# A decoder block on one core: the self-attention scores from two matmuls on stacked high and low parts instead of three on masked keys

## The chip, the core and the metric

The kernel runs on one core of a Trainium2 chip. Its engines each have a queue of their own: TensorE (PE, matrix products, with PEld for the loading of the stationary operand), VectorE (DVE), ScalarE (ACT), GpSimd (POOL) and SyncE (SP, here only an issuer of transfers). The metric is device time in microseconds (us) of the whole kernel; less is better.

## What is computed

A decoder layer with pre-normalisation on 8 batch rows of 128 tokens with 512 features: self-attention (32 query heads of 16 features, 8 key and value groups, rotary embedding, causal mask), cross-attention on a context (32 heads of 128, 8 groups), and a router that mixes 64 expert biases. The change lies in the scores of the first part:

```
q = (x @ Wq).reshape(b, t, 32, 16).transpose(0, 2, 1, 3)
k = (x @ Wk).reshape(b, t, 8, 16).transpose(0, 2, 1, 3)
q, k = _apply_rope(q, cos, sin), _apply_rope(k, cos, sin)
k_h = jnp.repeat(k, 4, axis=1)
scores = jnp.einsum('bhqd,bhkd->bhqk', q, k_h) / math.sqrt(16)
attn = softmax(where(causal, min, scores))
```

## The kernel before

Products that need more than one pass of TensorE's quick number format (fp32r) are made of two parts: an operand is rounded to a high part, and what is left is the low part; `product3` adds high by low, high by high and low by high in PSUM.

The program has a start (rows are normalised, weights are split into parts), the self stage (8 batch rows), the cross stage (8 groups of heads) and the router. Each engine's program is written out by hand, with semaphores between them; nothing is reordered, so the order of the calls in the code is the order on each queue.

The self stage is a loop over the rows `r`, and a row has eight slots `u`, `self_slot(r, u)`, each with four of the 32 heads. The chain of a slot is: TensorE transposes the probabilities of slot u (`transpose_probs`), ScalarE copies them out (`take_probsT`), TensorE multiplies them with the values (line 1321) and makes the scores of slot u + 2. Meanwhile, for slot u + 1, VectorE masks the scores and finds the maxima (`mask_scores`), ScalarE takes the four exponentials (behind its copy for slot u), VectorE inverts their sums (`invert_sums`), and GpSimd multiplies (`normalise`, two halves). The transposes of slot u + 1 wait for the second half.

The rest of a slot is work that fills TensorE: the cross keys and values of row r (`make_kx` in slots 0 and 1, `make_vx` in 4 to 6), and the queries, keys and values of row r + 1 (`make_q` in slot 2, `make_kv` in 3). `turn_kx` and `turn_q` transpose what comes of it, and ScalarE's `take_...` functions copy the banks out between the exponentials. Two banks are shared closely: bank 5 holds the transposed cross keys until `take_kxT` has copied them, and then `make_vx` writes there; bank 7 holds the queries, then their transposes, then the output of the attention (line 1335, in slot 7).

For the scores, the rotated queries are transposed once (four transposes, one bank for all heads), ScalarE and VectorE take the high part `qT_h` and the low part `qT_l`. The 128 rows of such a block are eight heads of 16 features. The keys are transposed once (`turn_k`), and GpSimd and VectorE multiply their high and low parts by a 0/1 matrix `rows` into `kTz_h` and `kTz_l` (128 x 1024 each), so that each of eight blocks of keys has only one group's 16 features. A slot's scores are then one `product3`, three matmuls of 512 columns:

```
j, g = u // 2, slice(4 * (u % 2), 4 * (u % 2) + 4)
product3(bank[u % 2][:], [(qT_h[:, j, :], qT_l[:, j, :], kTz_h[:, g, :], kTz_l[:, g, :])])
```

In the text, "the start of a slot" is the start of its probability transposes, and times "into a slot" count from there.

Of the kernel before, what the change touches and what calls it, by code (L numbers as in the profile page):

```python
# [33 lines left out]
VZ = 9 * SD  # L34
HALF_TOK = 4 * P


def decoder(nc, x, ctx, pos, mask, wq_s, wk_s, wv_s, wo_s, wq_x, wk_x, wv_x, wo_x,
            router_w, router_b, expert_b, c_ident, c_causal, c_rope_self, c_rope_cross, c_rows, out):
# [3 lines left out]
    with ExitStack() as whole:  # L43
# [51 lines left out]
        rows = one("rows", [P, NG])  # L95
# [17 lines left out]
        qT_h, qT_l = one("qT_h", [P, GH, P], F32R), one("qT_l", [P, GH, P], F32R)  # L113
        kT_h, kT_l = one("kT_h", [P, P], F32R), one("kT_l", [P, P])
        kTz_h, kTz_l = one("kTz_h", [P, NG, P], F32R), one("kTz_l", [P, NG, P], F32R)
# [35 lines left out]
        def three(name, shape, dt=F32):  # L151
# [34 lines left out]
        vz_zero, rest_zero = sem("vz_zero"), sem("rest_zero")  # L186
# [7 lines left out]
        qT_ps, qT_hs, qT_ls, kT_ps, kT_hs, kT_ls = (sem(n) for n in ("qT_ps", "qT_hs", "qT_ls", "kT_ps", "kT_hs",  # L194
                                                                     "kT_ls"))
        kTz_hs, kTz_ls = sem("kTz_hs"), sem("kTz_ls")
# [38 lines left out]

        BATCHES = [(0, 3), (3, 6), (6, 8)]
        MIX_BANK = [2, 3, 6, 2, 3, 6, 7, 0]

        def piece_at(slot):

            n = slot + LEAD
            return (0, n) if n < 8 else (1, n - 8)

# [4 lines left out]
        def as_read(t):  # L248
# [15 lines left out]
                  wo1[:, 0:2, :], wo1[:, 2:4, :]]  # L264

# [7 lines left out]
        def loaded(k):  # L273

            return places[k % len(places)].rearrange("p i n -> p (i n)").rearrange("p (c n) -> p c n",
                                                                                   c=weights1[k][3])
# [5 lines left out]
        def _(sp):  # L282
# [4 lines left out]
            for k, (_, _, sources, blocks) in enumerate(weights1):  # L287
# [3 lines left out]
                if k >= len(places):  # L291
                    wait_for_split(sp, k - len(places) + 1)
# [3 lines left out]
            wait_for_split(sp, len(places))  # L296
# [5 lines left out]

            wait_for_split(sp, len(places) + 2)
# [10 lines left out]

            for u in range(RING):
                cross_weights(0, u)
# [64 lines left out]
        def _(pool):  # L381
            for started in (qr_ready, kxr_ready, kTz_hs, prob_ready, q_ready, ring_l):
# [3 lines left out]
            pool.dma_start(rows[:], c_rows).then_inc(small_in, 16)  # L386
            pool.dma_start(causal[:], c_causal).then_inc(small_in, 16)
            nc.gpsimd.memset(vz[:], 0.0).then_inc(vz_zero, 1)
            pool.wait_ge(pos_ready, 1)
# [14 lines left out]
            def query_sum(r):  # L404

                pool.wait_ge(qab_done, ONE + r + 1)
                pool.wait_ge(qT_ps, ONE + r)
                by_group = "p (g j d) -> p g j d"
                nc.gpsimd.tensor_tensor(qr[:].rearrange("p (j g d) -> p g j d", j=GH, g=NG),
                                        qa[:].rearrange(by_group, g=NG, j=GH), qb[:].rearrange(by_group, g=NG, j=GH),  # L410
                                        ALU.add).then_inc(qr_ready, 1)

            def spread_keys_high(r):

                pool.wait_ge(kT_hs, ONE + r + 1)
                pool.wait_ge(s_ready, ONE + r * NU)
                nc.gpsimd.tensor_tensor(kTz_h[:], as_read(kT_h[:]).unsqueeze(1).to_broadcast([P, NG, P]),
                                        rows[:].unsqueeze(2).to_broadcast([P, NG, P]), ALU.mult).then_inc(kTz_hs, 1)
# [23 lines left out]
            pool.wait_ge(small_in, 48)  # L442
            query_sum(0)
            spread_keys_high(0)
# [71 lines left out]
        def _(act):  # L516
            for started in (v_hs, xnT_hs, cxT_hs, v_taken, v_ready, vx_ready, qT_hs, kT_hs, kxT_ready, exp_done, pT_ready,
                            at_ready, oT_hs, ring_h):
# [56 lines left out]
            def take_kT(r):  # L575
                act.wait_ge(kT_ps, ONE + r + 1)
                act.wait_ge(kTz_hs, ONE + r)
                nc.scalar.copy(kT_h[:], bank[6][:, 0:P]).then_inc(kT_hs, 1)

            def take_qT(r):  # L580
                act.wait_ge(qT_ps, ONE + r + 1)
                act.wait_ge(s_ready, ONE + r * NU)
                nc.scalar.copy(qT_h[:], bank[7][:].rearrange("p (j t) -> p j t", j=GH)).then_inc(qT_hs, 1)
# [22 lines left out]
            def self_slot(r, u, last):  # L606
                n = r * NU + u
                take_probsT(u % 2, n, r * NU + max(u - 1, 0), bank[2 + u % 2])
                if u == 6 and not last:
                    take_qT(r + 1)  # L610
# [18 lines left out]
                if u == 7 and not last:  # L629
                    place_v(r + 1)  # L630
# [10 lines left out]
            take_kT(0)  # L641
            spread_of(1, NB, NB)
            load_table(ACT.Exp)
            take_qT(0)
# [135 lines left out]
        def _(dve):  # L780
            for started in (v_ls, pT_ls, xn_ready, xnT_ls, cxT_ls, qab_done, kab_done, kr_ready, kxab_done, kT_ls,
                            kTz_ls, qT_ls,
# [813 lines left out]
```

## Time and profile before

| | |
|---|---|
| runs shown | 885.37 us, median of 3 (884.38 to 886.26) |
| span of the profiled execution | 883.6 us, first to last instruction |
| TensorE busy | 833.9 us (94%) of the span, loading of weights 684.7 us beside it |
| VectorE, ScalarE, GpSimd busy | 571.1, 432.0 and 395.8 us |
| start, until the second slot of row 0 | 40.98 us, TensorE busy 20.62 us, granted clock 0.79 |
| one middle row of the batch | 39.52 us, TensorE busy 38.69 us, granted clock 1.00 |
| cross stage and router (352.4 to the end) | 531.2 us |

The profiled execution's own time is not given beside the span; the median of the runs is 1.8 us above the span (885.37 - 883.6), which is what lies around it. Busy times add up instructions that overlap in the pipeline once, so a busy TensorE may still be one that is paced by others. In timelines a line has the start, the duration, the engine, the line of code, the operation with the tiles out<-in, and in brackets the idle time before it and who ended it.

### The profile page before, as it was taken

The page shows a single profiled execution, that of the slowest core. Times are in us where ns is not written, and L with a number is a line of the kernel's source. Part 1 is how long each engine was busy: PE and PEld are TensorE (multiplying, and loading weights), DVE is VectorE, ACT ScalarE, POOL GpSimd, SP SyncE. Part 2 cuts the span into 40 slices and gives each one's busy share as a digit, 9 for nine tenths or more (in the row PEclk, how much of TensorE's full clock was granted, in tenths as well). Part 3 has the DMA queues.
Part 4 walks back from the last instruction along what each step waited for, and adds up shares of the span by engine and source line. Part 5 has one row for each costly group of instructions (what it writes and reads, how often), then busy time and mean ns, then how long its engine had stood idle before and what let it go on. Part 6 is the DMA issues. An engine that isn't in the chain of part 4 may idle for free.

```text
span 883.6 us, 16647 instructions
## 1 busy us (share of the span) xinstructions
PE 833.9 (94%) x4440; PEld 684.7 (77%) x4440; DVE 571.1 (65%) x2002; ACT 432.0 (49%) x1443; POOL 395.8 (45%) x438
## 2 busy tenths in 40 slices
PE   4699999999999999899999999999999999999997
PEld 3487877878787867678888788888788888888773
DVE  5855454645555464777777667677576677677787
ACT  3655556555564577334444434444344444444642
POOL 6643433434443344465445455545355555554200
PEclk9699999999999999999999999999999999999998
DMA  9811101010101101430121211211211211200002
GB/s 313 206 31 42 47 12 59 0 59 0 59 24 36 47 1 49 132 107 29 35 83 37 85 36 36 83 36 30 79 36 36 83 36 46 73 14 7 8 1 95
DMA packets 49344, 49.21 MB, mean 56 GB/s; under 512 B 2672, under 2 KB 37632, under 8 KB 49296
## 3 DMA queue, kind: packets, MB, share of 16 engines
q1 hardware_dynamic: 48784, 47.56, 17.6%
q0 software_dynamic: 512, 1.14, 0.4%
q8 instruction: 15, 0.25, 0.1%
q14 instruction: 33, 0.27, 0.1%
HBM read 38.20 MB, written 10.49 MB: 55 GB/s over the span
## 4 chain that ended last, share of the span: by engine, by line
PE 72%; issue 14%; DVE 6%; POOL 3%; ACT 3%; DMA 0%; POOLq 0%; DVEq 0%; ACTq 0%
PE bank L1199 10%; PE bank L1201 10%; PE bank L1200 10%; PE bank L1482 6%; PE bank L1478 6%; PE bank L1479 6%; PE bank L1418 6%; PE bank L1207 5%; PE bank L1335 3%; POOL probs L400 3%; PE bank L1321 3%; PE bank L1511 2%; PE bank L1509 2%; PE bank L1508 2%; PE bank L1187 1%
## 5 line engine op out<-in xcount | busy, mean ns | idle before, releaser
L400 POOL TENSOR_TENSOR probs<-exps,rsums 128x256 f32<-128x256 f32 x256 | 162.8, 649 | 199.2 <-DVE rsums L826 198.3
L541 ACT ACTIVATE exps<-neg_scores,neg_max 128x128 f32<-128x128 f32 x512 | 199.3, 393 | 12.9 <-DVE neg_max L818 12.9
L1199 PE MATMUL bank<-xn2T_l,wq_h 128*128 128x512 f32 x256 | 106.2, 415 | 1.5 <-DVE X L902 0.8
L736 ACT CAST pT_h<-bank 128x512 fp32r<-128x512 f32 x64 | 37.4, 585 | 137.1 <-PE bank L1207 137.1
L1201 PE MATMUL bank<-xn2T_h,wq_l 128*128 128x512 f32 x256 | 101.2, 395 | 0.0
L1478 PE MATMUL bank<-wo_l,oT_h 128*128 128x512 f32 x256 | 100.6, 393 | 0.3 <-issue 0.3
L1200 PE MATMUL bank<-xn2T_h,wq_h 128*128 128x512 f32 x256 | 100.8, 394 | 0.0
L1479 PE MATMUL bank<-wo_h,oT_h 128*128 128x512 f32 x256 | 99.8, 390 | 0.0
L740 ACT CAST oT_h<-bank 128x512 fp32r<-128x512 f32 x64 | 37.5, 587 | 122.7 <-PE bank L1511 122.7
L541 ACT ACTIVATION_READ_ACCUMULATOR exps<-neg_scores,neg_max 128x1 f32 x512 | 97.2, 190 | 0.0
L474 POOL TENSOR_TENSOR Q<-ra,rb 128x512 f32<-128x512 f32 x64 | 83.9, 1311 | 18.1 <-DVE rb L1014 18.1
L826 DVE RECIPROCAL rsums<-sums 128x2 f32<-128x2 f32 x256 | 35.1, 160 | 83.2 <-ACT exps L541 80.5
L550 ACT COPY probsT<-bank 128x512 f32<-128x512 f32 x64 | 37.6, 587 | 103.5 <-PE bank L1207 103.3
L1207 PEld LDWEIGHTS bank<-ident,probs 128*128 128x128 f32 x512 | 62.6, 141 | 31.8 <-issue 11.2
L818 DVE CUSTOM_DVE_ANT_0 neg_scores<-bank,causal 128x128 f32<-128x128 f32 x256 | 59.2, 287 | 43.0 <-PE bank L1201 42.1
L461 POOL TENSOR_TENSOR wq_l<-ring,wq_h 128x512 fp32r<-128x512 f32 x32 | 41.4, 1293 | 101.8 <-ACT wq_h L668 101.8
L1207 PE MATMUL bank<-ident,probs 128*128 128x128 f32 x512 | 78.1, 275 | 7.4 <-POOL probs L400 7.3
L461 POOL TENSOR_TENSOR wo_l<-ring,wo_h 128x512 fp32r<-128x512 f32 x32 | 41.3, 1291 | 89.0 <-ACT wo_h L668 89.0
L841 DVE TENSOR_TENSOR oT_l<-bank,oT_h 128x512 fp32r<-128x512 f32 x64 | 44.3, 692 | 43.9 <-ACT oT_h L740 43.7
L1012 DVE TENSOR_TENSOR ra<-bank,table 128x512 f32<-128x512 f32 x64 | 44.3, 692 | 43.5 <-PE bank L1201 43.3
L1321 PEld LDWEIGHTS bank<-probsT,vz 128*128 128x128 f32 x512 | 65.0, 191 | 6.6 <-ACT probsT L550 3.3
L1321 PE MATMUL bank<-probsT,vz 128*128 128x128 f32 x512 | 68.3, 276 | 1.7 <-ACT probsT L550 1.7
(174 smaller groups left out, 1862.0 us busy)
## 6 DMA issues: line engine op xcount, KB each, us to landing
ring<-in_L_xattn_Wq SPq DMA_DIRECT2D x32, 256.0 KB, 2.8
ring<-in_L_xattn_Wo SPq DMA_DIRECT2D x32, 256.0 KB, 2.6
k_cross<-kxT SPq DMA_DIRECT2D x8, 512.0 KB, 3.2
v_cross<-vx SPq DMA_DIRECT2D x8, 512.0 KB, 2.6
k_g<-k_cross SPq DMA_DIRECT2D x8, 512.0 KB, 4.4
v_in<-v_cross SPq DMA_DIRECT2D x8, 512.0 KB, 5.5
X<-in_x SPq DMA_DIRECT2D x8, 256.0 KB, 7.4
cx<-in_ctx SPq DMA_DIRECT2D x8, 256.0 KB, 2.6
```

The lines of the kernel that those rows point to most:

```text
L400: nc.gpsimd.tensor_tensor(probs[:, i, h], exps[:, i, h], rsums[:, i, h].unsqueeze(2).to_broadcast([P, UH // 2, P]), ALU.mult)\
L461: nc.gpsimd.tensor_tensor(to, piece, as_read(high), ALU.subtract).then_inc(ring_l, 1)
L474: nc.gpsimd.tensor_tensor(Q[:, head, half * HALF_TOK:(half + 1) * HALF_TOK], ra[:, i], rb[:, i], ALU.add).then_inc(q_ready, 1)
L541: last = nc.scalar.activation(exps[:, i, h, :], neg_scores[:, i, h, :], ACT.Exp, bias=neg_max[:, i, h:h + 1], scale=-1.0, accum_out=sums[: ...
L818: last = nc.vector.tensor_tensor_reduce(out=neg_scores[:, i, h, :], in0=ps[:, h * P:(h + 1) * P], in1=added, scale=-scale, scalar=BIG, op0 ...
L1199: nc.tensor.matmul(ps, a_h, b_l, start=(first and t == 0), stop=False)
L1200: nc.tensor.matmul(ps, a_h, b_h, start=False, stop=False)
L1201: last = nc.tensor.matmul(ps, a_l, b_h, start=False, stop=(final and t == len(terms) - 1))
L1207: last = nc.tensor.transpose(ps[:, h * P:(h + 1) * P], probs[:, i, h, :], ident[:])
L1321: done = nc.tensor.matmul(bank[4][:, j * P:(j + 1) * P], vz[:, g * P:(g + 1) * P], probsT[:, u % 2, i, :], start=(g == 0), stop=(g == NG - 1))
L1478: nc.tensor.matmul(bank[7][:], oT_h[:, h, :], wo_l[:, i, h, :], start=(h == 0), stop=False)
L1479: nc.tensor.matmul(bank[7][:], oT_h[:, h, :], wo_h[:, i, h, :], start=False, stop=False)
```

## The change

Queries and keys are no longer transposed and then split and masked; they are split first. For each pair of heads (one of the first and one of the last 16 heads) the 128 rows of a stationary block are: for each of the two heads, high, low, high, low part of its 16 features. The keys lie as high, high, low, low, and of the eight groups two at a time are set into a block-diagonal operand `kz` of 256 columns (64 rows for one group, 64 for the other, zeros elsewhere, set once). One matmul of 256 columns so gives the scores of two heads with all four products of parts; a slot has two.

What it adds for that: `query_high` (ScalarE, 128 x 1024 out of `qr`, each part written twice), `query_low` (GpSimd, two subtractions of 128 x 512), `key_high` (ScalarE), `key_low` (VectorE), four times four transposes of queries instead of four (`turn_q(r, j)`, j = 0 to 3, in slots 5, 6, 7 and in slot 0 of the row itself), four transposes of keys instead of one (`turn_k`, in slot 6 instead of 4), two copies into `kz` (`place_keys`) and four copies into `q4T` (`take_queries`, two by ScalarE, two by VectorE). What goes: `kTz_h` on GpSimd, `kTz_l` and both low parts from PSUM on VectorE, both high parts from PSUM on ScalarE, and the transfer of `rows`. The stacked queries `q4` lie in the tile `ring`, so the first four cross weights are loaded later (after the queries of the last row are turned), and the last four self-stage weight loads go to other places (`AGAIN`).

```diff
+        q4 = ring[:].rearrange("p i n -> p (i n)").bitcast(F32R)            .rearrange("p (c g u s d) -> p g c u s d", c=NG * GH // 2, g=2, u=2, s=2)
+        k4 = one("k4", [P, PAIRS, 2, 2, 2, SD], F32R)
+        q4T = one("q4T", [P, GH, PAIRS, P], F32R)
+        kz = one("kz", [P, PAIRS, 2, P], F32R)
...
+        TURN_Q_BANK = [7, 7, 6, 6]
...
+        AGAIN = {7: 2, 8: 3, 9: 5, 10: 6}
...
-                if k >= len(places):
-                    wait_for_split(sp, k - len(places) + 1)
+                if k in AGAIN:
+                    wait_for_split(sp, AGAIN[k] + 1)
...
             with sp.Fori(0, NB - 1) as r:
                 row_stores(r, False)
+            sp.wait_ge(qT_ps, ONE + GH * NB)
+            for u in range(RING):
+                cross_weights(0, u)
             row_stores(NB - 1, True)
...
+            def query_low(r):
+
+                pool.wait_ge(q2_hs, ONE + r + 1)
+                for u in range(2):
+                    last = nc.gpsimd.tensor_tensor(q4[:, :, :, u, 1, :], twice_q()[:, :, :, u], as_read(q4[:, :, :, u, 0, :]),
+                                                   ALU.subtract)
+                last.then_inc(q2_ls, 1)
...
-                if u == 6 and not last:
-                    spread_keys_high(r + 1)
                 if not last or u + 1 < NU:
                     normalise((u + 1) % 2, n + 1, n)
+                if u == 4 and not last:
+                    query_low(r + 1)
...
+            def query_high(r):
+
+                act.wait_ge(qr_ready, ONE + r + 1)
+                act.wait_ge(qT_ps, ONE + GH * r)
+                nc.scalar.copy(q4[:, :, :, :, 0, :], twice_q()).then_inc(q2_hs, 1)
...
+            def place_keys(r):
+
                 act.wait_ge(kT_ps, ONE + r + 1)
...
                 act.wait_ge(s_ready, ONE + r * NU)
...
+                turned = bank[6][:].rearrange("p (i t) -> p i t", i=PAIRS)
+                nc.scalar.copy(kz[0:HALF_P, :, 0, :], turned[0:HALF_P])
+                nc.scalar.copy(kz[HALF_P:P, :, 1, :], turned[HALF_P:P]).then_inc(kz_ready, 1)
...
                 take_probsT(u % 2, n, r * NU + max(u - 1, 0), bank[2 + u % 2])
                 if u == 6 and not last:
-                    take_qT(r + 1)
+                    place_keys(r + 1)
...
                 if u == 3:
                     if not last:
                         take_v(r + 1)
+                        query_high(r + 1)
                     take_kxT(r, 0)
                 if u == 4:
                     if not last:
-                        take_kT(r + 1)
+                        key_high(r + 1)
                     take_vx(r, 0)
                 if u == 5:
                     take_kxT(r, 1)
+                    if not last:
+                        take_queries(r + 1, 0, r * NU + 2)
...
                 if u == 7 and not last:
+                    take_queries(r + 1, 2, r * NU + 6)
                     place_v(r + 1)
                     take_cxT(r + 1)
...
-                if u == 0 and not first:
-                    add_attention(r - 1)
+                if u == 0:
+                    if not first:
+                        add_attention(r - 1)
+                    take_queries(r, 3, r * NU)
                 if u == 1 and not last:
                     norm_row(r + 1)
-                if u == 6 and not last:
-                    spread_keys_low(r + 1)
-                    low_qT(r + 1)
                 if not last or u + 1 < NU:
                     invert_sums((u + 1) % 2, n + 1)
...
                     if u == 4:
-                        low_kT(r + 1)
+                        key_low(r + 1)
+                    if u == 6:
+                        take_queries(r + 1, 1, r * NU + 4)
...
+            def scores(r, u):
+
+                j, odd = divmod(u, 2)
...
+                for m in range(2):
+                    last = nc.tensor.matmul(bank[u % 2][:, 2 * m * P:2 * (m + 1) * P], q4T[:, j, 2 * m + odd, :],
+                                            kz[:, 2 * m + odd, :, :], start=True, stop=True)
+                last.then_inc(s_ready, 1)
...
                 if u == 0:
+                    turn_q(r, 3)
                     make_kx(r, 0)
...
                     turn_kx(r, 1)
                     if not last:
-                        turn_q(r + 1)
+                        turn_q(r + 1, 0)
                 if u == 5:
                     make_vx(r, 1, range(0, 1))
                 if u == 6:
+                    if not last:
+                        turn_k(r + 1)
                     make_vx(r, 1, range(1, EC))
+                    if not last:
+                        turn_q(r + 1, 1)
                 if u == 7 and not last:
+                    turn_q(r + 1, 2)
                     turn_context(r + 1)
```

Three places of the queues, word for word in their order, with what each instruction waits for. The first is ScalarE in slots 3 and 4 of a row (`vs` is the copy of the values, `kxT` that of the first half of the transposed cross keys, `probsT` that of slot 4's probabilities). Before:

```order
L541 ACTIVATE exps,sums<-neg_scores,neg_max 128x128
L566 COPY vs<-bank 128x128 [waits v_ready,kab_done,kv_ps]
L591 ISA
L593 ISA [waits pool_weight_l,weight_l,kxT_ps]
L594 COPY kxT<-bank 128x512 [waits kv_stored]
L548 REGISTER_ALU
L550 COPY probsT<-bank 128x512 [waits av_done,pT_ps]
```

And now, where `ring<-qr` is `query_high`:

```order
L558 ACTIVATE exps,sums<-neg_scores,neg_max 128x128
L583 COPY vs<-bank 128x128 [waits v_ready,kab_done,kv_ps]
L595 ISA [waits qr_ready]
L596 CAST ring<-qr 128x2x16x2x16 [waits qT_ps]
L625 ISA
L627 ISA [waits pool_weight_l,weight_l,kxT_ps]
L628 COPY kxT<-bank 128x512 [waits kv_stored]
L565 REGISTER_ALU
L567 COPY probsT<-bank 128x512 [waits av_done,pT_ps]
```

The high part of the queries has come to stand between the values and the cross keys; the cross keys' copy and that of the probabilities moved behind it.

The second is VectorE in slot 0, from the statistics of the row before to the inverted sums of slot 1. Before:

```order
L793 BN_AGGR one_row<-stats 128x2 [waits stats_done]
L796 ISA [waits aggr_done]
L796 COPY mean_var<-one_row 128x2
L825 ISA [waits mv_done]
L826 RECIPROCAL rsums<-sums 128x2 [waits exp_done]
L825 REGISTER_ALU
L826 RECIPROCAL rsums<-sums 128x2 [waits exp_done]
```

And now, where `q4T<-bank` is `take_queries(r, 3)`:

```order
L835 BN_AGGR one_row<-stats 128x2 [waits stats_done]
L838 ISA [waits aggr_done]
L838 COPY mean_var<-one_row 128x2
L935 REGISTER_ALU [waits mv_done]
L936 REGISTER_ALU [waits qT_ps]
L937 CAST q4T<-bank 128x512 [waits s_ready]
L867 ISA
L868 RECIPROCAL rsums<-sums 128x2 [waits exp_done]
L867 REGISTER_ALU
L868 RECIPROCAL rsums<-sums 128x2 [waits exp_done]
```

A copy out of PSUM now stands ahead of the inverted sums.

The third is ScalarE in the start, from the values of row 0 to the last weights that the first slot needs (`wk_h<-wo`). Before:

```order
L566 COPY vs<-bank 128x128 [waits v_ready,kab_done,kv_ps]
L578 CAST kT_h<-bank 128x128 [waits kTz_hs,kT_ps]
L524 ACTIVATE spread<-mean_var,eps 128x7 [waits mv_done]
L533 ACT_TABLE_LOAD
L533 ACTIVATE unused<-eps 128x1
L583 CAST qT_h<-bank 128x512 [waits s_ready,qT_ps]
L572 COPY vz<-vs 128x8x16 [waits av_done,v_taken,vz_zero]
L555 CAST wk_h<-wo 128x1024 [waits weight_in5]
L555 CAST wk_h<-wo 128x1024 [waits weight_in6]
```

And now:

```order
L583 COPY vs<-bank 128x128 [waits v_ready,kab_done,kv_ps]
L596 CAST ring<-qr 128x2x16x2x16 [waits qT_ps,qr_ready]
L602 CAST k<-kr 128x2x4x32 [waits kT_ps,kr_ready]
L609 CAST kz<-bank 64x4x128 [waits s_ready,kT_ps,kz_zero]
L610 CAST kz<-bank 64x4x128
L616 CAST q4T<-bank 128x512 [waits s_ready,qT_ps] x2
L541 ACTIVATE spread<-mean_var,eps 128x7 [waits mv_done]
L550 ACT_TABLE_LOAD
L550 ACTIVATE unused<-eps 128x1
L589 COPY vz<-vs 128x8x16 [waits av_done,v_taken,vz_zero]
L572 CAST wk_h<-wo 128x1024 [waits weight_in5]
L572 CAST wk_h<-wo 128x1024 [waits weight_in6]
```

The table load and the two weight parts moved behind four more copies, of which the first and the last wait for GpSimd, VectorE and TensorE in turn.

## Rows read from the trace of the kernel before

**Rows 1.** Windows, slots 0, 1+2, 3 to 6: length, PE, PEld, DVE, ACT, POOL busy.
```profile
154.91:159.74 4.83, 4.83 (x28) 4.11 (x27) 3.31 (x11) 2.13 (x9) 1.19 (x2) 1.00 0.00 0
159.74:169.91 10.17, 10.17 (x60) 8.63 (x59) 6.51 (x29) 4.85 (x19) 5.04 (x6) 1.00 0.00 0
169.91:173.81 3.90, 3.90 (x32) 3.72 (x31) 2.07 (x14) 2.52 (x11) 2.52 (x3) 1.00 0.00 0
173.81:178.85 5.04, 5.04 (x29) 4.24 (x28) 1.54 (x11) 3.31 (x12) 1.23 (x2) 1.00 0.00 0
178.85:182.57 3.72, 3.72 (x28) 3.15 (x26) 1.29 (x10) 2.60 (x10) 1.23 (x2) 1.00 0.00 0
182.57:187.66 5.09, 4.57 (x25) 3.54 (x24) 3.51 (x12) 3.08 (x11) 3.09 (x3) 1.00 0.41 126
```

**Rows 2.** Timeline of TensorE, parts of the same row (start, duration, operation).
```profile
158.96 0.48 PE L1199 MATMUL bank<-kTz_l,qT_h 128*128 128x512 f32 x1
...
170.26 0.36 PE L1199 MATMUL bank<-wkv_l,xnT_h 128*128 128x256 f32 x1
...
170.58 0.28 PE L1201 MATMUL bank<-wkv_h,xnT_l 128*128 128x256 f32 x1
...
179.72 0.60 PE L1187 MATMUL bank<-ident,qr 128*128 128x128 f32 x4
...
180.08 0.48 PE L1199 MATMUL bank<-wv_l,cxT_h 128*128 128x512 f32 x1
```

**Rows 3.** Timeline of ScalarE, GpSimd and TensorE, slot 3 and start of 4.
```profile
170.54 0.59 ACT L550 COPY probsT<-bank 128x512 f32<-128x512 f32 x1 [2.77 <-PE bank L1207]
...
171.02 0.40 ACT L541 ACTIVATE exps<-neg_scores,neg_max 128x128 f32<-128x128 f32 x1
...
172.95 0.61 POOL L400 TENSOR_TENSOR probs<-exps,rsums 128x256 f32<-128x256 f32 x1 [0.15 <-DVE rsums L826]
...
173.67 0.59 ACT L594 COPY kxT<-bank 128x512 f32<-128x512 f32 x1
...
174.40 0.47 PE L1199 MATMUL bank<-wv_l,cxT_h 128*128 128x512 f32 x1
```

**Rows 4.** Timeline of VectorE, slot 6.
```profile
186.20 0.21 DVE L826 RECIPROCAL rsums<-sums 128x2 f32<-128x2 f32 x2
```

**Rows 5.** Timeline of VectorE, just before and in slot 0.
```profile
153.50 0.69 DVE L841 TENSOR_TENSOR cxT_l<-bank,cxT_h 128x512 fp32r<-128x512 f32 x1 [0.50 <-ACT cxT_h L588]
...
155.22 0.69 DVE L902 TENSOR_TENSOR X<-bank,X 128x512 f32 x1 [0.20 <-PE bank L1335]
...
157.61 0.27 DVE L826 RECIPROCAL rsums<-sums 128x2 f32<-128x2 f32 x2
```

**Rows 6.** Timeline of TensorE, slot 2.
```profile
165.46 0.47 PE L1199 MATMUL bank<-wq_l,xnT_h 128*128 128x512 f32 x1
```

**Rows 7.** Groups by line (busy us, mean ns), whole span.
```profile
L461 POOL TENSOR_TENSOR wq_l<-ring,wq_h 128x512 fp32r<-128x512 f32 x32 | 41.4, 1293 | 101.8 <-ACT wq_h L668 101.8
...
L440 POOL TENSOR_TENSOR wk_l<-kxT,wk_h 128x1024 fp32r<-128x1024 f32 x1 | 3.4, 3354 | 0.0
...
L876 DVE TENSOR_TENSOR kr<-ka,kb 128x128 f32<-128x128 f32 x8 | 3.1, 391 | 0.3
```

**Rows 8.** Timeline of the start, VectorE, ScalarE and TensorE.
```profile
20.13 0.81 DVE L876 TENSOR_TENSOR kr<-ka,kb 128x128 f32<-128x128 f32 x1
...
21.53 0.26 ACT L566 COPY vs<-bank 128x128 f32<-128x128 f32 x1
...
23.77 0.30 ACT L524 ACTIVATE spread<-mean_var,eps 128x7 f32<-128x7 f32 x1 [1.08 <-DVE mean_var L949]
...
26.15 1.99 ACT L555 CAST wk_h<-wo 128x1024 fp32r<-128x1024 f32 x2
...
29.82 2.53 DVE L841 TENSOR_TENSOR wk_l<-wo,wk_h 128x1024 fp32r<-128x1024 f32 x1
...
33.90 1.09 PE L1207 MATMUL bank<-ident,probs 128*128 128x128 f32 x4 [4.12 <-POOL probs L400]
```

More of the change, by code:

```diff
@@ L381, in _ @@
         def _(pool):
-            for started in (qr_ready, kxr_ready, kTz_hs, prob_ready, q_ready, ring_l):
+            for started in (qr_ready, q2_ls, kxr_ready, prob_ready, q_ready, ring_l):
                 pool.sem_inc(started, ONE)
@@ L640, in _ @@
             take_v(0)
-            take_kT(0)
+            query_high(0)
+            key_high(0)
+            act.wait_ge(kz_zero, 1)
+            place_keys(0)
+            take_queries(0, 0, 0)
+            take_queries(0, 2, 0)
             spread_of(1, NB, NB)
             load_table(ACT.Exp)
-            take_qT(0)
             act.wait_ge(vz_zero, 1)
@@ L883, in rotate_kx, with key_low, take_queries @@
                     .then_inc(kxab_done, 1)
-            def low_kT(r):
-                dve.wait_ge(kT_hs, ONE + r + 1)
-                dve.wait_ge(kTz_ls, ONE + r)
-                low(kT_l[:], bank[6][:, 0:P], kT_h[:]).then_inc(kT_ls, 1)
-            def spread_keys_low(r):
-                dve.wait_ge(kT_ls, ONE + r + 1)
-                dve.wait_ge(s_ready, ONE + r * NU)
-                nc.vector.tensor_tensor(kTz_l[:], kT_l[:].unsqueeze(1).to_broadcast([P, NG, P]),
-                                        rows[:].unsqueeze(2).to_broadcast([P, NG, P]), ALU.mult).then_inc(kTz_ls, 1)
-            def low_qT(r):
-                dve.wait_ge(qT_hs, ONE + r + 1)
-                low(qT_l[:], bank[7][:].rearrange("p (j t) -> p j t", j=GH), qT_h[:]).then_inc(qT_ls, 1)
+            def key_low(r):
+                dve.wait_ge(k2_hs, ONE + r + 1)
+                for u in range(2):
+                    last = low(k4_of(1)[:, :, :, u], twice_k()[:, :, :, u], k4_of(0)[:, :, :, u])
+                last.then_inc(k2_ls, 1)
+            def take_queries(r, j, after):
+                dve.wait_ge(qT_ps, ONE + GH * r + j + 1)
+                dve.wait_ge(s_ready, ONE + after)
+                nc.vector.tensor_copy(q4T[:, j], bank[TURN_Q_BANK[j]][:].rearrange("p (i t) -> p i t", i=PAIRS))\
+                    .then_inc(qT_by_dve, 1)
             def add_attention(r):
@@ L959, in _ @@
             first_statistics(range(1, NB // 2))
-            dve.wait_ge(small_in, 48)
+            dve.wait_ge(small_in, 32)
             rotate_q(0)
             rotate_k(0)
+            key_low(0)
             first_statistics(range(NB // 2, NB))
-            low_kT(0)
-            spread_keys_low(0)
-            low_qT(0)
+            take_queries(0, 1, 0)
             invert_spread(1, 1, NB)
@@ L1294, in self_slot @@
                 if u == 4:
-                    if not last:
-                        turn_k(r + 1)
                     make_vx(r, 0)
@@ L1325, in self_slot @@
                     pe.wait_ge(masked, ONE + 2 * n + 2)
[L1326 to L1328 removed]
+                    scores(r + (u + 2) // NU, (u + 2) % NU)
                 if u == 7:
@@ L1346, in _ @@
             turn_k(0)
-            turn_q(0)
-            wait_for_row(0)
+            for j in range(GH - 1):
+                turn_q(0, j)
             for u in range(2):
-                scores(u)
+                scores(0, u)
             wait_for_split(pe, KEY_W)
```

136 lines of the change are left out of this document (75 added, 61 removed).

## The prediction

> **What bounds the kernel now.** The page comes first: TensorE is busy almost everywhere, and the change cuts TensorE's work, so the first look says gain. The second view is a row of the batch cut at its slots. TensorE is busy for the whole of slots 0 to 5 and lacks 0.52 us in slot 6 [rows 1]. But equal busy shares hide two limits, as the third view, the timeline, shows. One is TensorE's own work. The other is the chain of a slot: in slot 3 the copy of the probabilities starts 0.63 us after the slot (169.91), the exponentials 1.11 after it, GpSimd's second product 1.93 after those, and that takes 0.61 [rows 3]. With 0.06 until the next transposes a slot cannot be shorter than 1.11 + 1.93 + 0.61 + 0.06 = 3.71 us. Slot 5 stands on that floor (3.72), slot 3 is 0.18 above it, and slots 0, 1, 2 and 4 stand on TensorE's work [rows 1]. So work taken from TensorE counts only in some slots, and what is put on the other queues ahead of the chain counts at once.
>
> **The change, TensorE alone.** Three score matmuls take 0.78 us (158.96 to the slot's end at 159.74); two matmuls of 256 columns take 0.32 behind transposes [rows 2], so 0.46 goes in each of eight slots. Four transposes take 0.36, so 0.09 each [rows 2]; fifteen more are 1.35. Net that is 8 x 0.46 - 1.35 = 2.3 us of TensorE work less per row. Now slot by slot what ends last.
>
> **Slot 0 (4.83).** TensorE: -0.46 for scores, +0.36 for `turn_q(r, 3)`. VectorE decides: ScalarE's copy for `take_queries(2)` goes ahead of the context's (0.48, the spacing of such copies [rows 3]), so VectorE's `cxT_l` and the masks behind it end 0.48 later; the residual add had 0.20 to spare [rows 5] and comes about 0.28 later. Then the new copy out of PSUM stands before the inverted sums. No row shows one on VectorE; a subtraction of that size takes 0.69 with 0.60 to the next [rows 5], so I take 0.65, bounds 0.5 and 0.8. The inverted sums move from 157.61, 2.70 into the slot, to 3.63. From inverted sums to the next transposes it takes 1.46 (186.20 to 187.66 [rows 1, 4]). The slot ends at 5.09: +0.26.
>
> **Slots 1 and 2 (10.17).** `make_q` waits for `xnT_l`, which hangs on VectorE's rotation of the cross keys made in slot 1. It started at 165.46, 5.72 after slot 1 began and 0.47 into slot 2 [rows 6]; it starts there again, though slot 2 begins 0.46 sooner. Only one of two cuts counts: -0.46.
>
> **Slot 3 (3.90).** TensorE's work falls to 3.44, below the floor: 3.71, -0.19.
>
> **Slot 4 (5.04).** The costliest new wait. `query_high` goes ahead of `take_kxT` on ScalarE. The cross keys' copy started at 173.67, 3.76 into slot 3 [rows 3]; a cast of 1,024 elements out of SBUF takes 0.95 to 1.04 (two in 1.99 [rows 8]), so it starts 1.0 later and ends at 3.76 + 1.0 + 0.59 = 5.35. Bank 5 is free only then, and `make_vx` on TensorE can start about 0.1 later, at 5.45; slot 3 is now 3.71 long, so that is 1.74 into slot 4. Before, it started 0.59 into it (174.40 [rows 3]). From there to the slot's end were 4.45 us, now 3.99. Slot 4 is 5.73 long: +0.69. Were the copy hidden, it would be about 4.45. The copy of the probabilities is late by the same wait, which moves the chain (below), not TensorE, whose products come last.
>
> **Slot 5 (3.72).** That late copy starts 3.76 + 1.0 + 0.48 - 3.71 = 1.53 into slot 4, the exponentials at 2.01, GpSimd's products end at 4.55. Then come the two subtractions of `query_low`, 1.29 each by the plain subtraction of that size [rows 7]; they end at 7.13, 1.40 into slot 5. TensorE waits for them after 0.8, then makes the transposes (0.36), three matmuls (0.86 with their beginning), the products (0.81) and the scores (0.32): 3.8, +0.08. The price is bounded below by the floor (3.71) and above by 1.68 for each (half of 3.35 beside a busy VectorE [rows 7]): +0.8 more.
>
> **Slot 6 (5.09).** The real gain: VectorE's two big operations no longer stand before the inverted sums, which came at 3.63 (186.20 [rows 4]). In their place ScalarE sets the keys, two copies (0.48 apart [rows 3]) before the exponentials, once the key transposes are out at about 1.1. Exponentials at 2.1, 2.54 to the end of the products: 4.70. TensorE has 4.5. -0.39.
>
> **Slot 7.** Its transposes, copy, products, copy, output follow each other; TensorE waits within it, and neither the shorter scores nor four more transposes reach its end. 0.
>
> Sum of a loop pass: 0.26 - 0.46 - 0.19 + 0.69 + 0.08 - 0.39 = -0.01 us. Seven passes give nothing. The last row makes no next queries: its slot 4, paced by TensorE, keeps its 0.46, so -0.5.
>
> **The start.** Before, the high and low parts came out of two banks at once. Now they are a relay. `query_high` and `key_high` start after the values' copy (21.53 + 0.26 [rows 8]) and end at 23.1; `key_low` on VectorE beside GpSimd's `query_low`: the nearest row is `kr`, 0.81 beside GpSimd at 20.13, against (3.13 - 0.81)/7 = 0.33 in the rows where GpSimd rests [rows 7, 8]. Two take 1.5, to 24.6. Four cold transposes, 1.09 (33.90 [rows 8]), to 25.7; the keys are set by 26.8, queries 0 copied by 27.3, their bank is filled again by 28.4, the third block transposed by 29.3, and copied by 29.9. Only then comes `spread`, at 23.77 before: 6.1 later. From `spread` to the last weights were 26.15 - 23.77 = 2.38, less 0.46 for the copy `qT_h` that went: 1.92, then casts for 1.99: exponentials at 33.8. VectorE's last low part starts there, 2.53 (29.82 [rows 8]), to 36.4; inverted sums and products as above, 1.46: the first transposes at 37.9 instead of 33.90, **+4.0**. Bounds: `key_low` at 0.33 each gives +3.1; a later landing of the last weights, now sent at 36.4 and used at 41, up to 0.8 more (512 KB lands in 4.4 to 5.5 in the page's list). The loads of the first cross weights, behind the last row's queries now, have two slots of cover (15 us by rows 1) against 2.8 us of landing and cost nothing; without that cover each us late is one.
>
> The Trainium skill, "SBUF — State Buffer", section "SBUF: two separate sides", speaks against the change here: it says that VectorE with two SBUF inputs and GpSimd share a port pair that one of them holds for a whole instruction while the other stands still. The row above shows a stretch of 0.48, less than a whole GpSimd instruction. By the rule `key_low` would wait for both subtractions, to about 25.9, and the sum would be 1.3 higher.
>
> **Sum.** 883.6 + 4.0 - 0.1 - 0.5 = 887.0 span, and with the 1.8 around it 888.8 us, against a median of 885.4.
>
> **Rivals.** *TensorE decides after all.* For it speaks its busy share, against it that slots 3 and 5 already stand on the chain. It would give 8 x -2.3 + 4.0 = -14.4: 871. The Trainium skill, "Perfetto Trace Analysis", "Identifying the Most-Contended Engine", would have it so: it names the engine with most work as the one to relieve, though it warns that TensorE's busy time misleads. *The cross keys' copy is hidden:* if ScalarE's queue does not hold it, slot 4 is 1.28 shorter in seven rows, -9.0 + 3.4: 880. It decides from where the copy is less than 0.5 us late. Against it stands the order of the queue. Both end faster, 6% each. *The start is cheaper*, 2 us or less: 886.8, no change; the relay has no slack in my list, so 17%. *GpSimd's subtractions are slow* (1.68 each): slot 5 +0.8, seven times, 5.6 more: 894. GpSimd's are slow only where VectorE works from SBUF, and in slot 5 it reads PSUM: 13%. That the scores do not get cheaper is possible too (256 columns at the 0.20 of a first one): +0.08 in TensorE's slots, 1 to 2 us in all.
>
> **Numbers.** My forecast, 887.1 to 892, has 58%. Less than 0.2% (1.8 us) this kernel's measurement can hardly tell from no change: faster 0.12, same 0.17, slower 0.71. The range goes from 885.6 (cheap start, rows as forecast) to 895 (slow subtractions and a late landing).
>
> **What would show it.** Right: in slot 4 TensorE waits 1.1 to 1.2 us for `kxT` before the values' products; slot 5 waits 0.4 to 0.7 for GpSimd; slot 6 is below 4.9; a middle row is 39.2 to 39.8; the first probability transposes stand at 37 to 39. Wrong: a row below 38.5 (TensorE decides), or above 40.2 (a wait I do not have), or a start within 2 us of before.

## The result, and the profile after

The kernel before takes 884.88 us (median of 8 runs, 883.79 to 887.54), the changed one 890.07 us (8 runs, 888.14 to 892.69). The ratio is 1.0059, with a 95% interval of 1.0043 to 1.0075: slower, by 5.2 us. The forecast was 888.8, in a range of 885.6 to 895.0.

First the page of the changed kernel: its span, the busy line, and the shares of the chain that ended last.

```profile
span 890.1 us, 16889 instructions
...
PE 818.4 (92%) x4496; PEld 681.7 (77%) x4496; DVE 578.0 (65%) x2010; ACT 454.3 (51%) x1475; POOL 400.3 (45%) x446
...
PE 61%; issue 22%; POOL 6%; DVE 6%; ACT 2%; POOLq 0%; DVEq 0%; ACTq 0%
```

Next the whole stretch from the first probability transposes of the self rows to the first ones of the cross stage, as one window (length, then busy time of TensorE, its weight loads, VectorE, ScalarE, GpSimd, then the granted clock, DMA share and GB/s). Here is the kernel before:

```profile
33.90:379.30 345.40, 331.74 (x1873) 267.32 (x1874) 189.76 (x852) 193.40 (x695) 141.91 (x171) 0.99 0.15 44
```

and here the changed one:

```profile
40.72:386.12 345.40, 316.35 (x1921) 263.09 (x1922) 195.97 (x860) 212.87 (x723) 146.75 (x178) 0.99 0.15 46
```

TensorE has 15.4 us less to do, and the stretch lasts as long to the hundredth. It only begins 6.8 us later. So two questions are separate: where the rows lose what TensorE saves, and what makes the start longer.

The slots of a middle row of the changed kernel, in the same columns, slots 0 to 7 and the whole row (before: [rows 1]):

```profile
161.86:166.91 5.05, 4.93 (x31) 4.21 (x29) 4.07 (x16) 2.13 (x9) 1.19 (x2) 1.00 0.00 0
166.91:171.75 4.84, 4.84 (x31) 4.28 (x31) 3.60 (x16) 2.72 (x10) 2.52 (x3) 1.00 0.00 0
171.75:176.62 4.87, 4.55 (x28) 3.84 (x27) 2.87 (x14) 2.24 (x9) 2.51 (x3) 1.00 0.00 0
176.62:180.34 3.72, 3.60 (x33) 3.40 (x31) 2.41 (x16) 2.33 (x11) 2.52 (x3) 1.00 0.00 0
180.34:185.94 5.60, 4.61 (x27) 3.90 (x28) 3.11 (x13) 4.40 (x14) 2.42 (x3) 1.00 0.00 0
185.94:189.69 3.75, 3.33 (x27) 2.98 (x26) 1.54 (x11) 3.08 (x11) 2.62 (x4) 1.00 0.00 0
189.69:194.64 4.95, 4.70 (x34) 4.05 (x32) 1.96 (x11) 3.91 (x12) 1.22 (x2) 1.00 0.37 106
194.64:201.41 6.77, 6.25 (x30) 4.07 (x31) 2.20 (x14) 3.86 (x13) 1.22 (x2) 1.00 0.29 116
161.86:201.41 39.55, 36.83 (x229) 30.73 (x228) 21.76 (x105) 24.67 (x87) 16.21 (x21) 1.00 0.10 33
```

The row is 39.55 where it was 39.52. Slots 1 and 2 lost 0.46 together, slot 6 0.14, slot 3 0.18; slot 0 gained 0.22 and slot 4 0.56. Slot 4 is where TensorE lacks most, 0.99 of the 5.60. The timeline of the same row shows why (start, duration, engine, line, operation; in brackets how long the engine was idle before, and for whom):

```profile
164.83 0.69 DVE L937 CAST q4T<-bank 128x512 fp32r<-128x512 f32 x1 [0.21 <-DVE mean_var L838]
...
165.44 0.22 DVE L868 RECIPROCAL rsums<-sums 128x2 f32<-128x2 f32 x2
...
180.30 1.05 ACT L596 CAST ring<-qr 128x1024 fp32r<-128x1024 f32 x1
...
181.25 0.59 ACT L628 COPY kxT<-bank 128x512 f32<-128x512 f32 x1
...
181.98 0.47 PE L1239 MATMUL bank<-wv_l,cxT_h 128*128 128x512 f32 x1 [0.99 <-ACT kxT L628]
...
184.18 2.01 DVE L883 TENSOR_TENSOR k<-kr,k 128x128 fp32r<-128x128 f32 x2
...
184.71 2.62 POOL L434 TENSOR_TENSOR ring<-qr,ring 128x512 fp32r<-128x512 f32 x2
...
187.38 0.66 PE L1293 MATMUL bank<-ident,ring 128*128 128x128 f32 x4 [0.42 <-POOL ring L434]
...
190.85 0.58 ACT L609 CAST kz<-bank 64x512 fp32r<-64x512 f32 x1
...
191.44 0.58 ACT L610 CAST kz<-bank 64x512 fp32r<-64x512 f32 x1
...
192.05 0.40 ACT L558 ACTIVATE exps<-neg_scores,neg_max 128x128 f32<-128x128 f32 x1
```

From top to bottom: in slot 0 the copy `q4T` stands ahead of the inverted sums, which come 3.58 into the slot. In slot 4 the cross keys' copy comes only behind ScalarE's `query_high` (1.05, begun just before the slot), and TensorE stands 0.99 for it. In slot 5 TensorE stands 0.42 for GpSimd's `query_low`. In slot 6 the two key copies stand ahead of the exponentials.

The start, in the same columns (before: [rows 8]):

```profile
20.46 1.00 DVE L918 TENSOR_TENSOR kr<-ka,kb 128x128 f32<-128x128 f32 x1
...
23.18 0.26 ACT L583 COPY vs<-bank 128x128 f32<-128x128 f32 x1
...
24.46 2.53 POOL L434 TENSOR_TENSOR ring<-qr,ring 128x512 fp32r<-128x512 f32 x2 [3.15 <-ACT ring L596]
...
24.72 2.42 DVE L883 TENSOR_TENSOR k<-kr,k 128x128 fp32r<-128x128 f32 x2 [3.26 <-ACT k L602]
...
27.20 1.11 PE L1277 MATMUL bank<-ident,k 128*128 128x128 f32 x4 [7.37 <-DVE k L883]
...
32.72 0.30 ACT L541 ACTIVATE spread<-mean_var,eps 128x7 f32<-128x7 f32 x1
...
34.63 1.99 ACT L572 CAST wk_h<-wo 128x1024 fp32r<-128x1024 f32 x2
...
40.72 1.09 PE L1247 MATMUL bank<-ident,probs 128*128 128x128 f32 x4 [7.67 <-POOL probs L420]
```

The values' copy `vs`, which ends the part that both kernels share, is at 23.18 here and at 21.53 before. Those 1.65 us are within chance: `vs` stands behind two weight casts that wait for their loads, and in the profiles of the nine experiments below, which leave ScalarE's queue up to it as it is in the changed kernel, it came between 20.78 and 23.68, in the middle at 21.66. The rest repeats. From `vs` to the first probability transposes it was 12.37 us in the one profile of the kernel before; it is 17.54 here, and 17.53 to 17.55 in the five experiments that change only the rows. By this measure the start costs 5.17 us, which is the measured loss. The measure has a weak side: in the kernel before `spread` waited 1.08 for VectorE's statistics [rows 8] and not for `vs`, so how the 12.37 would move with the loads no run shows.

### The profile page after: what moved, and what is told of

The parts are those of the page before. It is cut to its first block, busy times and chain, and to the rows that moved or that the text cites. A ratio compares the mean times of both kernels' runs of the same rounds, so it can differ in the third digit from the quotient of the medians.

```text
span 890.1 us, 16889 instructions
## 1 busy us (share of the span) xinstructions
PE 818.4 (92%) x4496; PEld 681.7 (77%) x4496; DVE 578.0 (65%) x2010; ACT 454.3 (51%) x1475; POOL 400.3 (45%) x446
## 4 chain that ended last, share of the span: by engine, by line
PE 61%; issue 22%; POOL 6%; DVE 6%; ACT 2%; POOLq 0%; DVEq 0%; ACTq 0%
PE bank L1239 8%; PE bank L1241 8%; PE bank L1240 8%; PE bank L1545 6%; PE bank L1549 6%; PE bank L1546 6%; PE bank L1485 6%; PE bank L1247 4%; POOL probs L420 4%; POOL ring L434 2%; PE bank L1578 2%; PE bank L1576 2%; PE bank L1575 2%; ACT exps L558 1%; PE bank L1227 1%
## 5 line engine op out<-in xcount | busy, mean ns | idle before, releaser
L1247 PEld LDWEIGHTS bank<-ident,probs 128*128 128x128 f32 x512 | 61.1, 142 | 30.5 <-issue 15.4
L1485 PE MATMUL bank<-k_g,Q 128*128 128x128 f32 x512 | 68.1, 276 | 1.5 <-POOL Q L491 1.5
L1549 PE MATMUL bank<-wo_h,oT_l 128*128 128x512 f32 x256 | 68.6, 390 | 0.0
```

The costliest lines, as they stand in the source:

```text
L1247: last = nc.tensor.transpose(ps[:, h * P:(h + 1) * P], probs[:, i, h, :], ident[:])
L1485: last = nc.tensor.matmul(bank[2 + b % 2][:, h * P:(h + 1) * P], Q[:, h, b * P:(b + 1) * P], k_g[:, i, b * P:(b + 1) * P], start=True, sto ...
L1549: last = nc.tensor.matmul(bank[7][:], oT_l[:, h, :], wo_h[:, i, h, :], start=False, stop=(h == GH - 1))
```

## The experiments

All start from the changed kernel. Times stand against the kernel before as it ran beside them (medians 884.81 in the first four, 884.52 in the next three that were timed). Differences to the changed kernel's 890.07 are between runs taken at different times, between which the kernel before moved by less than 0.4.

**The order of two copies in slot 3 (kx_first).**

```
                 if u == 3:
                     if not last:
                         take_v(r + 1)
-                        query_high(r + 1)
                     take_kxT(r, 0)
+                    if not last:
+                        query_high(r + 1)
```

> Only the order of two copies on ScalarE in slot 3 changes: the cross keys' copy (kxT) goes ahead of query_high. Theory A (a relay on ScalarE and GpSimd sets slots 4 and 5 together): the wait of 0.99 us for kxT goes and slot 4 falls from 5.60 to 4.6, but query_low on GpSimd still ends where it ended (7.0 us after slot 4's old start at 180.34), so TensorE stands for it in slot 5 instead, 1.0 us longer: slot 5 rises from 3.75 to 4.75. A middle row stays at 39.5, the time at 890 (889 to 891). Theory B (the wait for kxT is the cost, since it is the longest wait of the row): slot 5 stays at 3.75, a row is 38.55, seven rows give 7 us: 883.

Measured: 890.66 us, ratio 1.0073 (1.0050 to 1.0096). Slots 4 and 5 of a middle row, by windows, and TensorE's wait in slot 5, by the timeline:

```profile
181.14:185.87 4.73, 4.61 (x27) 3.90 (x27) 2.15 (x13) 4.38 (x14) 1.46 (x3) 1.00 0.00 0
185.87:190.58 4.71, 3.35 (x28) 2.99 (x26) 2.38 (x11) 3.18 (x11) 3.56 (x4) 1.00 0.00 0
```

```profile
188.26 0.66 PE L1294 MATMUL bank<-ident,ring 128*128 128x128 f32 x4 [1.36 <-POOL ring L434]
```

Slot 4 fell by 0.87 and slot 5 rose by 0.96: the largest wait of the row was removed and the row did not get shorter (39.63). The wait for `kxT` had 0.99; the wait for `query_low` grew from 0.42 to 1.36. Theory A holds and theory B falls.

**GpSimd's subtractions on VectorE (low_dve).** The rows' `query_low` stands on VectorE after the masks of slot 4, as two subtractions by `low(...)` on the same operands.

```
@@ GpSimd, self_slot
-                if u == 4 and not last:
-                    query_low(r + 1)
...
@@ VectorE, self_slot
                 if u == 1 and not last:
                     norm_row(r + 1)
+                if u == 4 and not last:
+                    query_low(r + 1)
                 if not last or u + 1 < NU:
                     invert_sums((u + 1) % 2, n + 1)
```

> Only query_low of the rows moves, from GpSimd (two subtractions, 2.62 us together) to VectorE, before the inverted sums of slot 4; the first row's stays on GpSimd. Theory A (relay): slot 4 stays at 5.60, held by kxT; in slot 5 the wait of 0.42 for GpSimd goes, but the slot then stands on its chain (copy, exponentials, products, 3.71): 3.75 to 3.71 and 890 again. Theory B (GpSimd's subtractions are the cost): the 0.42 go, 39.1 per row, 887. Theory C (VectorE has no room: its subtractions from SBUF delay the inverted sums of slot 4, which come at 183.13): slot 4 or 5 grows by 0.3 or more, 892 or more. On the side: key_low in slot 4 now runs beside a GpSimd that has only its products to do; if its 2.01 for two subtractions was the shared port, it falls to 1.0 to 1.4.

Measured: 889.32 us, ratio 1.0066 (1.0043 to 1.0088). Slots 4 and 5:

```profile
178.77:184.36 5.59, 4.59 (x27) 3.91 (x28) 3.52 (x15) 4.41 (x14) 1.23 (x2) 1.00 0.00 0
184.36:188.07 3.71, 3.29 (x27) 2.96 (x26) 1.40 (x11) 3.08 (x11) 1.23 (x2) 1.00 0.00 0
```

Slot 5 goes to its floor of 3.71 and no further, slot 4 stays. The row is 39.51. B and C fall. `key_low`, on the side, takes 0.91 for its two subtractions instead of 2.01, a little less than the 1.0 to 1.4 that stood in the expectation.

**Both (kx_low).**

> Both edits together: kxT ahead of query_high, and query_low of the rows on VectorE. Theory A (relay): slot 4 falls to 4.6, held by TensorE's own work and by the chain alike, slot 5 to 3.71, its floor: 1.0 less per row, 38.5, seven rows: 882.5 to 883.5, though neither edit alone gives anything. Theory B (independent costs): the sum of what the two gave alone. Theory D (TensorE's own work or the chain of the slot ends at 5.6 anyway): 890.

Measured: 884.17 us, ratio 0.9992 (0.9976 to 1.0008). Slots 4 and 5:

```profile
176.29:181.04 4.75, 4.62 (x26) 3.90 (x27) 3.43 (x15) 4.41 (x14) 1.23 (x2) 1.00 0.00 0
181.04:184.75 3.71, 3.30 (x27) 2.97 (x25) 1.49 (x12) 3.07 (x11) 1.23 (x2) 1.00 0.00 0
```

Two edits that give nothing alone give 5.9 us together (890.07 to 884.17), 0.82 in a row of 38.73. So slots 4 and 5 were one relay over ScalarE and GpSimd, not two independent waits. Theory A promised 1.0 a row and 882.5 to 883.5; slot 4 ends at 4.75, not 4.6, because the cross keys' copy still holds it a little: it ends at 176.93 (0.59 from 176.34), and TensorE's products start at 177.07, 0.78 into the slot, with TensorE idle for 0.13 of the slot.

**The fourth block of queries in slot 0 (q3_late).**

```
-                    take_queries(r, 3, r * NU)
...
                     invert_sums((u + 1) % 2, n + 1)
+                if u == 0:
+                    take_queries(r, 3, r * NU)
```

> Only the copy of the fourth block of queries on VectorE in slot 0 moves, from ahead of the inverted sums to behind them. My step for slot 0 says that this copy (0.61 to the next operation) holds the inverted sums: then slot 0 falls from 5.05 to TensorE's own work, 4.75 to 4.8, eight rows: 2.0 to 2.4 us less, 887.9. Rival: VectorE's total work in slots 0 and 1 sets make_q in slot 2 whatever its order; then slot 0 is shorter and slots 1 and 2 longer by as much, and the time stays at 890.

Measured: 887.29 us, ratio 1.0032 (1.0016 to 1.0048), 2.8 less than the changed kernel. Slot 0:

```profile
158.98:163.73 4.75, 4.75 (x31) 4.25 (x30) 3.93 (x15) 2.13 (x9) 1.19 (x2) 1.00 0.00 0
```

Slot 0 is now TensorE's own work, and slots 1 and 2 did not pay for it (9.63 after 9.71). The step for slot 0 holds.

**The keys behind the exponentials in slot 6 (keys_late).**

```
-                if u == 6 and not last:
-                    place_keys(r + 1)
...
                 if u == 6:
+                    if not last:
+                        place_keys(r + 1)
                     take_vx(r, 1)
```

> Only place_keys of the rows moves on ScalarE in slot 6, from ahead of the four exponentials to behind them. Theory A (the two key copies, 0.59 us each, hold the exponentials and so the slot's chain): the exponentials start 1.2 us sooner, the keys are ready 3.9 us into the slot, in time for the scores at its end, and slot 6 falls from 4.95 to TensorE's own 4.5 to 4.6: seven rows, 2.5 to 3.1 us, 887. Rival: the scores at the slot's end now wait for the keys, or the slot is TensorE's already (busy 4.70 of 4.95): slot 6 stays above 4.85, 889.5 to 890.5.

Measured: 886.42 us, ratio 1.0024 (1.0012 to 1.0037), 3.65 less than the changed kernel. Slot 6:

```profile
187.68:192.22 4.54, 4.54 (x33) 4.10 (x32) 1.96 (x11) 3.77 (x12) 1.23 (x2) 1.00 0.40 115
```

Slot 6 is TensorE's own work now. Only the order on ScalarE was changed, so that order had held it at 4.95. The median fell by more than the 2.5 to 3.1 that were expected; by the trace seven rows, each 0.44 shorter (39.11), give 3.1.

**The start in another order (early_casts).**

```
             key_high(0)
+            split_high1(range(5, 7))
+            act.wait_ge(vz_zero, 1)
+            place_v(0)
             act.wait_ge(kz_zero, 1)
             place_keys(0)
             take_queries(0, 0, 0)
-            take_queries(0, 2, 0)
             spread_of(1, NB, NB)
             load_table(ACT.Exp)
-            act.wait_ge(vz_zero, 1)
-            place_v(0)
-            split_high1(range(5, 7))
+            take_queries(0, 2, 0)
...
             rotate_k(0)
+            split_low1(range(3, 5))
             key_low(0)
             first_statistics(range(NB // 2, NB))
             take_queries(0, 1, 0)
+            split_low1(range(5, 7))
             invert_spread(1, 1, NB)
-            split_low1(range(3, 5))
             mask_scores(0, 0, 0, bank[0], causal[:], SELF_SCALE)
-            split_low1(range(5, 7))
```

> Only the start changes: ScalarE casts the last two pieces of the cross keys' weights and places the values in the gap before place_keys, and takes spread and the table of the exponentials before the third block of queries; VectorE makes its two low parts of these weights ahead of key_low and ahead of the first masks. Theory A (the start is one relay, and what stands behind it on ScalarE and VectorE, 1.9 + 2.0 + 2.5 us, comes after it for no reason but its order): from the values' copy to the first probability transposes 17.54 falls to 13.3 to 14, the time to 886 to 886.5, rows as before. Rival (the last weights land too late, or the early casts and GpSimd's subtractions hold key_low longer): 16.5 or more, 889 or more.

Measured: 885.79 us, ratio 1.0005 (0.9990 to 1.0021), 4.3 less than the changed kernel. The start:

```profile
21.64 0.26 ACT L583 COPY vs<-bank 128x128 f32<-128x128 f32 x1
...
23.05 1.99 ACT L572 CAST wk_h<-wo 128x1024 fp32r<-128x1024 f32 x2
...
35.78 1.09 PE L1247 MATMUL bank<-ident,probs 128*128 128x128 f32 x4 [4.24 <-POOL probs L420]
```

From `vs` to the first transposes 14.14 instead of 17.54, rows as they were (39.58). By the trace that is 3.40; the 4.3 of the medians differs from it by less than their interval. 14.14 is a little above the 13.3 to 14 that was expected. The casts fit into the gap in which ScalarE waits for the key transposes.

**What makes key_low slow (key_alone, pool_pieces).** One profile each, read at the start alone (single executions, 887.58 and 889.72 us, give no verdict on the time). In key_alone GpSimd begins the first row's `query_low` after `key_low`:

```
             query_sum(0)
+            pool.wait_ge(k2_ls, ONE + 1)
             query_low(0)
```

> Only one wait more at the start: GpSimd begins query_low of the first row when key_low on VectorE is done. If key_low's 2.42 for two subtractions come from GpSimd beside it, they fall to 0.9 to 1.0 (0.91 was read in a row where GpSimd had only its products to do), the key transposes start 1.4 sooner and the query transposes at the same time as before, so spread moves by less than 0.4. If the subtractions are slow by their shape (parts of a strided tile), 2.0 or more stay.

In pool_pieces GpSimd starts as in the changed kernel, with the same work in eight shorter instructions (`pieces` is 4 for the first row, `step` 4):

```
                 for u in range(2):
-                    last = nc.gpsimd.tensor_tensor(q4[:, :, :, u, 1, :], twice_q()[:, :, :, u], as_read(q4[:, :, :, u, 0, :]),
-                                                   ALU.subtract)
+                    for k in range(pieces):
+                        c = slice(k * step, (k + 1) * step)
+                        last = nc.gpsimd.tensor_tensor(q4[:, :, c, u, 1, :], twice_q()[:, :, c, u],
+                                                       as_read(q4[:, :, c, u, 0, :]), ALU.subtract)
```

> Only GpSimd's two subtractions of the first row's query_low are cut into eight of 128 columns, the same work in shorter instructions. Theory A (VectorE with two operands in SBUF stands still until GpSimd's running instruction ends, as the two key_low subtractions of 0.49 together became 2.42 beside two GpSimd instructions of 1.27): each now waits for the rest of a short instruction of 0.35 to 0.4, so key_low takes 1.0 to 1.3 for two, and GpSimd needs some 0.3 to 0.5 more for its eight. Theory B (the two engines share the port's rate all the while, so that VectorE is slow as long as GpSimd is busy): 2.2 to 2.6 stay.

Measured, key_alone first, then pool_pieces:

```profile
24.39 0.49 DVE L884 TENSOR_TENSOR k<-kr,k 128x128 fp32r<-128x128 f32 x2 [3.21 <-ACT k L603]
...
24.96 2.49 POOL L434 TENSOR_TENSOR ring<-qr,ring 128x512 fp32r<-128x512 f32 x2 [3.92 <-DVE k L884]
```

```profile
23.17 0.80 DVE L886 TENSOR_TENSOR k<-kr,k 128x128 fp32r<-128x128 f32 x2 [2.98 <-ACT k L605]
...
22.91 3.44 POOL L437 TENSOR_TENSOR ring<-qr,ring 128x128 fp32r<-128x128 f32 x8 [2.87 <-ACT ring L599]
```

The two subtractions take 0.49 alone, 2.42 beside two GpSimd instructions of 1.27, and 0.80 beside eight of 0.43, although GpSimd is busy longer then. So VectorE does not share a rate with GpSimd: it waits for the end of the instruction that runs. Read one by one, the two subtractions in pool_pieces end at 23.51 and 23.98, 0.14 and 0.16 after GpSimd's first and second piece (23.37 and 23.82). Both expectations had the direction and missed sizes: 0.9 to 1.0 was expected alone and 1.0 to 1.3 beside the pieces, and GpSimd's eight pieces take 0.91 more than its two instructions, not 0.3 to 0.5.

Up to the first transposes key_alone gains 0.59 (16.95 from `vs`) and pool_pieces 0.48 (17.06); less than 0.4 was expected of key_alone. `key_low` itself is shorter by 1.93 and 1.62, but GpSimd's `query_low` ends later, 4.60 and 4.72 behind `vs` instead of 3.81, and the query transposes wait for it.

**All five edits that helped (all):** kx_first, low_dve, q3_late, keys_late and early_casts.

> The five edits together: the cross keys' copy ahead of query_high, query_low of the rows on VectorE, the fourth block of queries behind the inverted sums, the keys behind the exponentials, the start's casts early. If they are independent beyond the pair that was shown to go together: 890.1 - 5.9 - 2.8 - 3 - 4 = 874 to 875, a row of 37.8 to 38.0. If TensorE or the chain of a slot binds sooner than that: 878 or more. Either way it would be below the kernel before, 884.8.

Measured: 875.21 us (4 runs), ratio 0.9894 (0.9872 to 0.9917). A middle row:

```profile
152.50:190.36 37.86, 36.37 (x229) 30.72 (x228) 21.94 (x107) 24.55 (x87) 13.64 (x19) 1.00 0.11 35
```

14.9 us less than the changed kernel and 9.3 less than the one before: the edits nearly add up (5.9 + 2.8 + 3.65 + 4.3 = 16.65 one by one). TensorE is busy for all but 1.49 us of the row, against 2.72 in the changed kernel. Whether the kernel before would gain from such edits too, no run shows; in its middle row TensorE lacked 0.83 us (39.52 - 38.69).

## Why the prediction was right, and where its sizes were off

**The rows.** Measured against forecast, per pass: slot 0 +0.22 (+0.26), slots 1 and 2 -0.46 (-0.46), slot 3 -0.18 (-0.19), slot 4 +0.56 (+0.69), slot 5 +0.03 (+0.08), slot 6 -0.14 (-0.39), slot 7 0 (0). The sum is +0.03, and -0.01 was forecast. That it is so close is partly luck: slot 6 was 0.25 worse than forecast, and slots 4, 5 and 0 together 0.22 better. Four mechanisms are also shown by an edit: q3_late for slot 0, kx_first and low_dve for slots 4 and 5, keys_late for slot 6. For slots 1 to 3 the trace alone speaks; TensorE's queries in slot 2 wait for `xnT_l` as forecast, and start 5.76 after slot 1 began (5.72 was forecast):

```profile
172.67 0.47 PE L1239 MATMUL bank<-wq_l,xnT_h 128*128 128x512 f32 x1 [0.32 <-DVE xnT_l L883]
```

Three smaller parts were the size that was given: two score matmuls of 256 columns take 0.32 (185.62 to the next slot at 185.94), GpSimd's subtractions 1.33 on average, and the floor of slots 3 and 5 is 3.71. The last row gave 0.27 (66.36 to 66.09, to the first transposes of the cross stage) instead of 0.5: its slot 4 fell by 0.49 (5.71 to 5.22), but its slot 0 rose by 0.31 (4.83 to 5.14), which the forecast had left out.

In slot 4 the cross keys' copy starts 4.63 into slot 3 (181.25 and 176.62) where 4.76 was forecast, so TensorE waits 0.99 and not the 1.1 to 1.2 that were named as a sign.

In slot 6 the size was off by 0.25. I had taken 0.48 from one key copy to the next, the spacing of copies of 128 partitions [rows 3]. These copies of 64 partitions follow each other at 0.59, and the exponentials come 0.61 behind the second. Slot 6 was to stay below 4.9 and has 4.95.

**The start** is the step that was mis-sized: +4.0 was forecast, it costs +5.17 from `vs`. `key_low` carries 0.9 of the 1.17: the price was 1.5 for two, it is 2.42. I took it from `kr`, 0.81 beside GpSimd [rows 8], and read that row as a stretch by part of an instruction. It was a wait for the rest of one. No run shows the 0.9 by itself: both edits that shorten `key_low` at the start make GpSimd end later. GpSimd's instruction, in the kernel before, was this:

```profile
19.52 1.26 POOL L409 TENSOR_TENSOR qr<-qa,qb 128x512 f32<-128x512 f32 x1 [1.60 <-issue]
```

It ended at 20.78, and `kr` ended at 20.94, 0.16 later. In the changed kernel `key_low` ends 0.15 after GpSimd's second subtraction (27.14 and 26.99), and in slot 4 it ends at 186.19, 0.17 after GpSimd's first one (about half of 2.62 after 184.71). Another 0.2 comes from the spacing of the key copies, and about 0.1 from the last products.

The Trainium skill, "SBUF — State Buffer", section "SBUF: two separate sides", had it right: the one that comes first holds the pair of ports for its whole instruction. The runs agree (0.49, 0.80 and 2.42), and the 1.3 us that the prediction worked out by that rule and left out of its sum would have made it 890.1. That this is the measured time to the tenth is partly luck: by the rule `key_low` would have ended 4.37 behind `vs` (25.9 and 21.53), it ended 3.96 behind it, and the key copies and the products made up the rest. The row alone could not show this, since a wait for the rest of an instruction looks like a slower one. Its end set beside GpSimd's end shows it.

In the profiled run the first transposes stand at 40.72 and not between 37 and 39: 1.17 of it is this step, 1.65 the landing of the weights. The later loads of the first cross weights cost nothing that the trace shows, as forecast: they are issued from 321.1 on and first used at 339.1. The cover that the prediction gives as two slots and 15 us is slots 0 to 2 by its rows (4.83 + 10.17), and those are three.

**The rivals.** TensorE does not decide: 15.4 us less work moved the rows by nothing. The cross keys' copy is not hidden: TensorE waits 0.99 for it. But the price of that rival, 9 us if the copy were hidden, was wrong. kx_first takes nearly all of this wait away, slot 4 then takes 4.73 and not 4.45, and 1.36 of waiting for `query_low` takes its place; the prediction had priced `query_low` in slot 5 only under a late slot 4. The cheaper start and the slow subtractions on GpSimd did not come.

What stays open is why a copy of 64 partitions holds the next one longer. These copies also write their blocks with gaps between them into `kz`, and no run separates the two.

## What to carry to other kernels

When work is taken from the busiest engine, walk the stage slot by slot and ask what else ends there; here the saving only came out (9.3 us below the kernel before) once the other engines' queues were put in another order in four places and one piece of work was moved from GpSimd to VectorE. A wait that is the largest of a row may be worth nothing by itself: before it is removed, look for the next link that comes at the same time, and try the two together. And where VectorE works with two operands from SBUF beside GpSimd, compare the ends of both instructions, not the durations.

## What the runs showed of the hardware

- Two subtractions of 128 columns on VectorE with both operands in SBUF: 0.49 us alone, 0.80 beside GpSimd instructions of 0.43, 2.42 beside two of 1.27. VectorE finished 0.14 to 0.17 after the end of the GpSimd instruction it had met (five readings: the kernel before, the start and slot 4 of the changed kernel, two in pool_pieces).
- In the changed kernel ScalarE's copies of 128 partitions and 512 columns out of PSUM last 0.56 to 0.60, and the next operation, where it waits for nothing else, starts 0.46 to 0.52 after; the key copies of 64 partitions and 512 columns last 0.58, and the next starts 0.59 to 0.61 after. With half the partitions these copies took more time in the queue, not less.
- The landing of the first weights moved the values' copy between 20.78 and 23.68 us in runs with the same ScalarE queue ahead of it: 2.9 us, as much as q3_late is worth. Parts of the start should be compared from a mark behind the loads.
